# Values as two scaled float16 halves, mixed on four 32-column groups, with row sums from the exponential

**Trace summary.** The page is one execution under the profiler, slowest core; times in us unless marked ns, Lnnn a source line. Parts: engine busy times, 40 slices in busy tenths (PEclk is TensorE's granted clock), DMA queues, the critical chain, the costliest instruction groups (busy, mean ns, idle before and its releaser), DMA issues. The chain is left out here.

```text
span 4015.4 us, 64275 instructions
## 1 busy us (share of the span) xinstructions
PE 3489.2 (87%) x22159; PEld 2787.0 (69%) x22159; DVE 2936.8 (73%) x5979; ACT 2563.5 (64%) x3388; POOL 1828.4 (46%) x1128
## 2 busy tenths in 40 slices
PE   6867623379999999999999999996889898799999
PEld 4645421257777777877777788884667667689999
DVE  4568789878878888788878888884767666464347
ACT  2334445558778887788878888882667666344433
POOL 0034410026655565565655656651767676360005
PEclk9988956599999999999999999997999999799999
DMA  1047700058878887787878878882559477643224
GB/s 49 0 95 128 147 5 1 1 142 150 143 139 148 140 147 140 139 153 136 151 137 141 153 140 155 153 157 56 99 91 171 84 124 137 199 138 97 76 78 144
DMA packets 1571361, 470.22 MB, mean 117 GB/s; under 512 B 1507175, under 2 KB 1565160, under 8 KB 1569768
## 3 DMA queue, kind: packets, MB, share of 16 engines
q1 hardware_dynamic: 1564903, 449.40, 58.8%
q0 software_dynamic: 6144, 16.79, 1.3%
HBM read 49.00 MB, written 39.58 MB: 22 GB/s over the span
## 5 line engine op out<-in xcount | busy, mean ns | idle before, releaser
L2320 DVE TENSOR_REDUCE d_neg_max<-psum 128x1 f32<-128x1024 f32 x512 | 624.9, 1220 | 247.9 <-PE psum L2061 242.3
L2210 ACT ACTIVATE psum<-psum,d_bias 128x1024 f32<-128x1024 f32 x512 | 557.6, 1089 | 335.3 <-DVE d_bias L2324 331.8
L2061 PE MATMUL psum<-d_KH,d_QH 128*128 128x512 f32 x2048 | 681.7, 414 | 17.7 <-DVE d_halves L2329 13.2
L2329 DVE SCALAR_TENSOR_TENSOR d_halves<-psum,d_halves 128x1024 f16<-128x1024 f32 x512 | 622.9, 1217 | 24.0 <-ACT d_halves L2217 21.2
L2061 PE MATMUL psum<-d_KL,d_QH 128*128 128x512 f32 x2048 | 637.7, 393 | 0.0
L2061 PE MATMUL psum<-d_KH,d_QL 128*128 128x512 f32 x2048 | 637.3, 392 | 0.0
L2020 POOL TENSOR_TENSOR d_KC<-d_KC,d_tap_of 128x1024 f32<-128x1024 f32 x126 | 301.8, 2395 | 559.9 <-ACT d_tap_of L2200 559.9
L2217 ACT ACTIVATE d_halves<-psum 128x1024 f16<-128x1024 f32 x512 | 521.7, 1019 | 3.5
L2061 PEld LDWEIGHTS psum<-d_KH,d_QH 128*128 128x128 f32 x2048 | 360.5, 189 | 129.4 <-issue 43.4
L2061 PEld LDWEIGHTS psum<-d_KH,d_QL 128*128 128x128 f32 x2048 | 385.1, 188 | 86.6
L2061 PEld LDWEIGHTS psum<-d_KL,d_QH 128*128 128x128 f32 x2048 | 384.8, 188 | 86.5
(11 more groups left out here) (515 smaller groups left out, 7481.8 us busy)
## 6 DMA issues: line engine op xcount, KB each, us to landing
f_weights_raw<-in_L_ffn_packed_dram SPq DMA_DIRECT2D x10, 1088.0 KB, 16.0
f_tile<-expert_rows SPq DMA_DIRECT2D x71, 128.0 KB, 2.2
f_expert_out<-f_tile SPq DMA_DIRECT2D x71, 128.0 KB, 1.7
d_probsT<-d_halves SPq DMA_TRANSPOSE x512, 4.3
f_tile<-f_kept_rows SPq DMA_DIRECT2D x64, 128.0 KB
expert_rows<-d_group_mixT SPq DMA_DIRECT2D x7, 1024.0 KB, 11.6
residual_stream<-in_x_dram SPq DMA_DIRECT2D x4, 1024.0 KB, 9.5
f_kept_rows<-residual_stream SPq DMA_DIRECT2D x4, 1024.0 KB, 8.5
```

The costliest lines, as they stand in the source:

```text
L2061: last = t.matmul(scores_at(u)[:, cols], q_part[:, ch, j * P:(j + 1) * P], k_part[hh % 2][:, ch, cols], start=k == 0, stop=k == 5)
L2210: a.activation(scores_at(u), scores_at(u), ACT.Exp, bias=bias[u % 2][:, 0:1])\
L2320: v.tensor_reduce(neg_max[u % 2][:], scores_at(u), AXIS.X, ALU.max, negate=True)\
L2329: v.scalar_tensor_tensor(halves[u % 4][:, 1, :], scores_at(u), LIFT, halves[u % 4][:, 0, :], ALU.mult, ALU.subtract).then_inc(probs_low.se ...
```

**Timings so far.**

- time, median of 3 runs: 4005.49 us (4002.89 to 4012.54)
- span of the profiled execution: 4015.4 us
- busy in the span: TensorE, VectorE, ScalarE, GpSimd: 3489.2, 2936.8, 2563.5, 1828.4 us
- busy in the stage, 1600 to 2100 us: TensorE, VectorE, ScalarE, GpSimd: 495.89, 413.29, 406.23, 288.60 us of 500
- TensorE's granted clock and the DMA engines' busy share there: 1.00, 0.82

**Task.**

```python
def _L1_attn_ref(query, Wq, bq, Wk, bk, Wv, bv, Wo, bo, conv_w, conv_b):
    H, DH = 16, 16                     # b, s, e = 4, 1024, 256
    Q, K, V = ...                      # (query @ W.T + b), split into heads: b, h, s, dh
    scores = jnp.einsum('bhqd,bhkd->bhqk', Q, K) / np.sqrt(dh)
    x = scores.transpose(0, 2, 1, 3).reshape(b * s, h, s)
    x = lax.conv_general_dilated(x, conv_w, (1,), [(1, 1)], ...)   # over the keys, heads as channels
    scores = (x + conv_b[None, :, None]).reshape(b, s, h, s).transpose(0, 2, 1, 3)
    weights = jax.nn.softmax(scores, axis=-1)
    out = jnp.einsum('bhqk,bhkd->bqhd', weights, V).reshape(b, s, e)
    return out @ Wo.T + bo
```

**Modification.** The values are kept as two float16 halves, after a scaling by a power of two that is worked out from the weights; the output weights take the inverse of the scale. A stationary tile holds both halves of one head (32 columns) and no column of ones. The mix of a group is one call: in each of four rounds four 32-column groups take two key tiles times the two halves of the probabilities, all four units as 512 columns. The row sums come from the exponential's `accum_out`. The transposed probabilities lie in two buffers of four units, which were three of two.

```diff
-        V = sb("V", [P, TB, H, WIDE], BF16)
+        V = sb("V", [P, 2, TB, H // 2, 2 * HD], F16)
-        probsT = [sb(f"probsT{i}", [P, 2 * TB, 2, P], F16) for i in range(3)]
+        probsT = [sb(f"probsT{i}", [P, 2 * TB, 4, P], F16) for i in range(2)]
...
                 for u in range(ALL):
-                    p, i = u // 2, u % 2
-                    if i == 0 and p >= 3:
-                        sp.wait_ge(mixed.sem, mixed.at(p - 2))
+                    group, i = u // 4, u % 4
+                    if i == 0 and group >= 2:
+                        sp.wait_ge(mixed.sem, mixed.at(group - 1))
                     sp.wait_ge(probs_low.sem, probs_low.at(u + 1))
-                    sp.dma_start_transpose(probsT[p % 3][:, :, i, :], halves[u % 4][:].rearrange("p a s -> p (a s)"))\
-                        .then_inc(turned[p % 3].sem, 16)
+                    sp.dma_start_transpose(probsT[group % 2][:, :, i, :],
+                                           halves[u % 4][:].rearrange("p a s -> p (a s)")).then_inc(turned[i].sem, 16)
...
-                def mix_values(p):
-                    h, at = 2 * p // TB % H, p % 2 * 2 * P
...
-                    for k in range(TB):
-                        for part in range(2):
-                            last = t.matmul(mix_bank[part * WIDE:(part + 1) * WIDE, at:at + 2 * P], V[:, k, h, :],
-                                            probsT[p % 3][:, part * TB + k, :, :].rearrange("p i q -> p (i q)"),
-                                            start=k == 0, stop=k == TB - 1)
+                def mix_values(group):
+                    hh = 4 * group // TB
+                    side, h = hh // 8 % 2, hh % 8
...
+                    for k in range(0, TB, 2):
+                        for lane in range(4):
+                            part, tile = lane % 2, k + lane // 2
+                            last = t.matmul(mix_bank[lane * 32:(lane + 1) * 32, :], V[:, side, tile, h, :],
+                                            probsT[group % 2][:, part * TB + tile, :, :]
+                                            .rearrange("p i q -> p (i q)"), start=k == 0, stop=k == TB - 2)
                     last.then_inc(mixed.sem, 1)
...
                 def exps(u):
                     a.wait_ge(bias_ready.sem, bias_ready.at(u + 1))
-                    a.activation(scores_at(u), scores_at(u), ACT.Exp, bias=bias[u % 2][:, 0:1])\
-                        .then_inc(probs_ready.sem, 1)
+                    a.wait_ge(inverted.sem, inverted.at(u // 4 - 3))
+                    a.activation(scores_at(u), scores_at(u), ACT.Exp, bias=bias[u % 2][:, 0:1],
+                                 accum_out=sums[u // 4 % 4][:, u % 4, :]).then_inc(probs_ready.sem, 1)
...
                 def normalize(group):
-                    units = back_bank.rearrange("p (u f e) -> p u f e", u=4, f=2)
+                    parts = back_bank.rearrange("p (u s e) -> p u e s", u=4, e=HD)
...
-                    v.tensor_reduce(prob_sum[:].rearrange("p u a -> p (u a)"), units[:, :, :, PARTS * HD], AXIS.X,
-                                    ALU.add).then_inc(sums_ready.sem, 1)
-                    v.tensor_reduce(group_sum[:], units[:, :, :, 0:PARTS * HD]
-                                    .rearrange("p u f (r e) -> p u e f r", r=PARTS), AXIS.XY, ALU.add)\
-                        .then_inc(parts_added.sem, 1)
-                    v.wait_ge(sums_ready.sem, sums_ready.at(group + 1))
-                    v.reciprocal(inv_sum[:], prob_sum[:]).then_inc(inverted.sem, 1)
+                    v.tensor_reduce(group_sum[:], parts, AXIS.X, ALU.add).then_inc(parts_added.sem, 1)
+                    v.wait_ge(probs_ready.sem, probs_ready.at(4 * group + 4))
+                    v.reciprocal(inv_sum[:], sums[group % 4][:]).then_inc(inverted.sem, 1)
...
+                def values_low(b, side):
+                    v.wait_ge(v_high.sem, v_high.at(2 * b + side + 1))
+                    v.scalar_tensor_tensor(value_half(side, 1), value_whole(side), v_scale[:, 0:1],
+                                           value_half(side, 0), ALU.mult, ALU.subtract).then_inc(v_low.sem, 1)
```

More of the change, by code:

```diff
@@ L1863, in stage_conv_attention @@
     H, HD = 16, 16
-    PARTS = 3
-    WIDE = 64
     U = TB * H
     ALL = U * B
-    PAIRS = U // 2
     GROUPS = U // 4
     LIFT = float(1 << 14)
+    V_REACH = float(1 << 15)
     MIX_LAG = 5
@@ L1881, in stage_conv_attention @@
     v_ready = c("v_ready")
-    v_split = [c(f"v_part{i}") for i in range(PARTS)]
-    v_left = c("v_left")
+    v_high, v_low = c("v_high"), c("v_low")
+    v_bound = c("v_bound_steps")
+    v_scaled = c("v_scale_steps")
+    wo_scaled = c("wo_scaled")
     biased = c("biased")
@@ L1897, in stage_conv_attention @@
     probs_low = c("probs_low")
-    turned = [c(f"turned{i}") for i in range(3)]
+    turned = [c(f"turned{i}") for i in range(4)]
     mixed = c("mixed")
@@ L1901, in stage_conv_attention @@
     mix_back = c("mix_back")
-    sums_ready = c("sums_ready")
     inverted = c("inverted")
@@ L1928, in stage_conv_attention @@
         halves = [sb(f"halves{i}", [P, 2, S], F16) for i in range(4)]
-        probsT = [sb(f"probsT{i}", [P, 2 * TB, 2, P], F16) for i in range(3)]
+        probsT = [sb(f"probsT{i}", [P, 2 * TB, 4, P], F16) for i in range(2)]
         neg_max = [sb(f"neg_max{i}", [P, 1], F32) for i in range(2)]
+        sums = [sb(f"sums{i}", [P, 4, 1], F32) for i in range(4)]
+        v_squares, v_size = sb("v_squares", [P, 2], F32), sb("v_size", [P, 2], F32)
+        v_scale, wo_scale = sb("v_scale", [P, 1], F32), sb("wo_scale", [P, 1], F32)
         bias = [sb(f"bias{i}", [P, 1], F32) for i in range(2)]
@@ L1933, in stage_conv_attention @@
         group_sum = sb("group_sum", [P, 4, HD], F32)
-        prob_sum, inv_sum = sb("prob_sum", [P, 4, 1], F32), sb("inv_sum", [P, 4, 1], F32)
+        inv_sum = sb("inv_sum", [P, 4, 1], F32)
         mix = sb("mix", [P, TB, D], F32)
@@ L1945, in scores_at, with unit_turned, value_half @@
             return PS[:, (u % 3) * S:(u % 3 + 1) * S]
[L1947 to L1951, removed]
+        def unit_turned(u):
+            return turned[u % 4].at(16 * (u // 4 + 1))
+        def value_half(side, i):
+            return V[:, side, :, :, i * HD:(i + 1) * HD].rearrange("p t h e -> p (t h) e")
         def value_whole(side):
-            return n.xT[:, side, :].rearrange("p (t h e) -> p t h e", t=TB, e=HD)
+            return n.xT[:, side, :].rearrange("p (m e) -> p m e", e=HD)
         def turned_mix(b, tile):
@@ L2031, in _ @@
                 g.wait_ge(loaded.sem, loaded.at(16 * LOADS))
+                g.wait_ge(v_scaled.sem, v_scaled.at(2))
+                g.tensor_tensor(v_size[:, 1:2], v_size[:, 0:1], core.minus_half[:, 0:1], ALU.pow)\
+                    .then_inc(v_scaled.sem, 1)
                 for hh in range(H * B):
@@ L2064, in scores @@
                     last.then_inc(scored.sem, 1)
-                def mix_values(p):
-                    h, at = 2 * p // TB % H, p % 2 * 2 * P
[L2068 to L2072, removed]
-                    for k in range(TB):
-                        for part in range(2):
-                            last = t.matmul(mix_bank[part * WIDE:(part + 1) * WIDE, at:at + 2 * P], V[:, k, h, :],
-                                            probsT[p % 3][:, part * TB + k, :, :].rearrange("p i q -> p (i q)"),
-                                            start=k == 0, stop=k == TB - 1)
+                def mix_values(group):
+                    hh = 4 * group // TB
+                    side, h = hh // 8 % 2, hh % 8
+                    if h == 0 and group % 2 == 0:
+                        t.wait_ge(v_low.sem, v_low.at(hh // 8 + 1))
+                    for u in range(4 * group, 4 * group + 4):
+                        t.wait_ge(turned[u % 4].sem, unit_turned(u))
+                    t.wait_ge(mixT_moved.sem, mixT_moved.at(group))
+                    for k in range(0, TB, 2):
[4 more added lines that the diff above has]
+                                            .rearrange("p i q -> p (i q)"), start=k == 0, stop=k == TB - 2)
                     last.then_inc(mixed.sem, 1)
@@ L2102, in project @@
                     t.wait_ge(mixT_ready.sem, mixT_ready.at(4 * b + 4))
+                    t.wait_ge(wo_scaled.sem, wo_scaled.at(1))
                     if k:
@@ L2143, in _ @@
                     columns(0, k, wq, bank(4 + k), q_summed)
+                t.wait_ge(v_bound.sem, v_bound.at(2))
+                t.wait_ge(k_ready.sem, k_ready.at(1))
+                t.matmul(PS[:, 0:1], core.ones[:], v_squares[:, 0:1], start=True, stop=True).then_inc(v_bound.sem, 1)
+                t.wait_ge(v_scaled.sem, v_scaled.at(1))
                 t.wait_ge(k_ready.sem, k_ready.at(4))
@@ L2168, in _ @@
                     if u >= MIX_LAG + 2 and (u - MIX_LAG - 2) % 4 == 0 and (u - MIX_LAG - 2) // 4 < GROUPS * B:
-                        mix_values((u - MIX_LAG - 2) // 2)
```

(77 more changed lines are left out.)

**Effect.** New time over old: 0.978, so faster.

With the change the kernel takes 3922.18 us (median of 4 runs, 3912.23 to 3930.18) against 4009.01 us for the kernel before in the same comparison: ratio 0.978, 95% interval 0.9762 to 0.9798, 87 us less. The span of the profiled execution is 3910.5 us; it lies 12 us under the median, so differences of the two profiled spans are not the measured gain.

A forecast was written before the change was run, and what follows sets the result against it. The prediction took TensorE to set the pace of the stage's loop. From 4005 us it took 118 us for the shorter mixes and added 23 us for new waits and the scale's chain: 3910 us, range 3868 to 3968.

The forecast's parts named there:

- what came back: Loop and its start: 20 us of new waits and 3 us for the scale's chain, 23 us added to the time.
- this step: TensorE's mix of four units: four rounds of about 230 ns, 0.95 us; 0.92 us less in 128 groups, 118 us.
- TensorE as the pace setter: Stage's loop: TensorE sets the pace; VectorE's maxima idle 145.9 us, 144.2 on TensorE, one unit every 3.69 us.
- new waits: ScalarE in the loop: 192 ns accumulator reads in 512 exponentials, not absorbed in every burst of units, 20 us.
- the scale's chain ahead of the loop: Ahead of the loop: the chain for the values' scale adds 3 us.
- The estimate of ScalarE's slack: Exponentials on ScalarE: 0.65 us idle each, less 0.19 for the read and 0.23 TensorE no longer leaves, 0.23 us stays.
- The reduction of 512 elements: VectorE: the reduction of 384 elements at 547 ns becomes one of 512, estimated 0.7 us.
- The way to a slower kernel: Mix and score buffers: four streams no faster than two, reads lie open, about 4055 us; chance of slower 0.06.

**Why the forecast held, and which terms were off.**

The forecast was 3910 us, in a range of 3868 to 3968; 3922.18 us was measured (ratio 0.978, interval 0.9762 to 0.9798). Of the 12 us between them 3.5 are the kernel before, which ran 4005.49 us when the forecast was made and 4009.01 us in the comparison; 3 are the mix and 5 what came back, both below.

**The main cause of the gain is the short mix, and it is short because four column groups stream side by side where two did.** A mix of four units fell from 1.87 to 0.97 us on TensorE, which sets the pace of the loop; 0.90 us in 128 groups is 115 us. With the same sixteen matmuls put on one column group alone a mix took 3.56 us and the kernel 4214.33 us. With 32 matmuls of 256 columns in place of 16 of 512 it took 0.99 us and the kernel 3920.31 us, so neither the count of instructions nor that of weight loads made it. The total of columns is the same before and after (32 times 256, 16 times 512). The stationary tile changed too, from 64 bf16 columns to 32 float16 columns, but the pace of a group hardly: 512 columns took 222 ns on the one group, and 256 columns took 117 ns on each of the two before. What is left is the number of groups that share the columns. The forecast had this step nearly to the number: four rounds in 0.95 us, 118 us in all. The Trainium skill, "TensorEngine Tiling (Array Packing)", section "Key Properties", says that different tiles of the array can load weights and multiply in parallel, and its "Theoretical Speedup" gives up to fourfold for at most 32 columns; this case's traces agree, with 3.56 us on one group against 0.97 us on four.

**TensorE as the pace setter** held too. VectorE's maxima waited 144.2 us for TensorE's scores in 1,000 us before and still 100.1 us after, at 284 units where 271 were. It is also why a term of TensorE's time reaches the end nearly whole: of 332 us added by the mix on one group 292 came through.

**What came back was put too low, and too much of it on the read.** The forecast counted 20 us of new waits, on the ground that the accumulator read of each exponential and the shorter mix use up ScalarE's idle time, and 3 us for the scale's chain ahead of the loop. About 28 us came back (115 less 87). The length of the loop, from the first scores to the last mix but one, in the traces of four kernels tells the parts:

| | without the accumulator reads | with them |
|---|---|---|
| long mix, 1.87 us | 1856.63 us (the kernel before) | 1865.15 us (the kernel before with the sums from the exponential alone) |
| short mix, 0.97 us | 1761.74 us (the changed kernel without its row sums) | 1771.52 us (the changed kernel) |

Each is one trace; two variants of the changed kernel with a mix of 0.99 us had loops of 1772.37 and 1772.88 us. The reads cost 8.5 us beside the long mix and 9.8 us beside the short one, about half of the forecast's 20, while the whole times show the first difference not at all (ratio 1.0009, 0.9995 to 1.0022) and the second with intervals that overlap. The short mix, with what comes with it, takes 95 us off the loop without the reads and 94 us with them, where 126 mixes of 0.90 us less make 113: the other 18 us came back whether the reads were there or not, and the forecast's sum had no term of its own for them. That the 23 us forecast lie near the 28 is in part luck: the one part was put twice too high, the other was not priced.

That a shorter mix brings such waits is shown by the changed kernel with its mix on one group, where a mix is 2.59 us longer and the rest of the loop's work is the same: TensorE idled 15.2 us of that loop and idles 35.3 in the changed kernel's, and its wait for the low halves, which free a score buffer, was 8.6 us and is 21.0. With the reads in the kernel before, at a mix of 1.87 us, the two are 23.2 and 14.7 us. So a shorter mix leaves TensorE less time in which the others catch up. Some 12 to 13 of the 18 us are idle time of TensorE; the rest is in no wait that the records name, and which engine sets these waits is not shown.

**The estimate of ScalarE's slack** missed as a size. It took the read's 192 ns and 0.23 us of shorter period from 0.65 us of idle time for each unit, and came to 0.23 us; the exponentials kept 213.9 us over 512 units, 0.42 us. The period shortened by 0.17 us (3.69 to 3.52), not 0.23, and the read takes less of ScalarE's order than its duration. These two timelines of ScalarE show an exponential and what follows it, before and after:

```profile
1508.91 1.09 ACT L2210 ACTIVATE psum<-psum,d_bias 128x1024 f32<-128x1024 f32 x1 [0.49 <-DVE d_bias L2324]
1509.92 1.14 ACT L2200 ACTIVATE d_tap_of<-d_K,d_taps 128x1024 f32<-128x1024 f32 x1
```

```profile
1960.17 1.09 ACT L2222 ACTIVATE psum<-psum,d_bias 128x1024 f32<-128x1024 f32 x1
1961.19 0.19 ACT L2222 ACTIVATION_READ_ACCUMULATOR psum<-psum,d_bias 128x1 f32 x1
1961.28 1.14 ACT L2211 ACTIVATE d_tap_of<-d_K,d_taps 128x1024 f32<-128x1024 f32 x1
```

From the exponential to the tap it was 1.01 us and is 1.11 us: the read begins before the exponential's record ends and the tap before the read's does, so 0.19 us of record cost 0.10 us of order. With the sums from the exponential put alone into the kernel before this adds up: 0.10 us in 512 units is 51 us, of which the exponentials' idle time gave 40.3 (335.3 to 295.0) and the loop 8.5.

**The small terms.** The scale's chain was put at 3 us; from the stage's first matmul with the query weights to the first scores it took 0.7 us more than before (18.29 against 17.62 us). The reduction of 512 elements was estimated at 0.7 us and took 681 ns. The way to a slower kernel, four streams no faster than two and the reads open in every turn of the score buffers, did not come: four streams took 0.97 us where two took 1.87, and of the reads' 102 us some 10 reached the end.

**What to carry to other kernels.**

When the mix of an attention has few stationary columns, count the columns that each column group of the array has to stream, not the matmuls: the same total of columns took 3.56, 1.87 and 0.97 us on one, two and four groups, and splitting the matmuls in two changed nothing. Then subtract what the shorter stretch gave the other engines: here 18 of 115 us came back, because the mix had also been the time in which they caught up. An accumulated sum that rides on an operation of an engine with idle time is cheap but not free: the records of 512 reads came to 102 us and cost the loop 9 to 10 us, with the long mix as with the short one.

**What the hardware did that was not expected.**

Another order of the matmuls over the column groups cost nothing. With eight that alternate between two groups and then eight between the other two a mix took 0.99 us, as against 0.97 us with all four in turn, though one group alone passes a matmul of 512 columns in 222 ns and so needs 0.89 us for its four. The trace of that run shows how: in the first 0.13 us of its mix four matmuls had started, as many as with all four groups in turn,

```profile
L2082 PE MATMUL psum<-d_probsT,d_V 128*32 128x512 f16 x4 | 0.4, 390 | 0.0
```

where with all sixteen on one group a single one had:

```profile
L2083 PE MATMUL psum<-d_probsT,d_V 128*32 128x512 f16 x1 | 0.4, 390 | 0.0
```

The first two groups can account for two of the four, as one group starts one matmul in that time. So the other two groups began at once, with matmuls that stand ninth and tenth in the kernel's list, ahead of six that stand before them. The records do not name the column group, so this is concluded from the starts and not read off.

The accumulator read of ScalarE shows 199 ns and costs about 0.10 us in front of the next independent operation.
